# Self-attention softmax in a transformer kernel: per-group exponentials replaced by one per unit, with the maxima added by TensorE and the normalising on GpSimd

## What was changed

In both self-attentions: the value halves (`sv`) are no longer split; VectorE alone writes them as fp32, adding the bias where there is one. VectorE takes the negated maxima, TensorE adds them to the scores in PSUM by an fp32 product of the identity with the maxima spread over 512 columns (`ad`), ScalarE takes one exponential over all 512 columns, VectorE sums the groups and takes the reciprocals (`an`), GpSimd multiplies (`nm`). The turned probabilities stay fp32, written by one ScalarE copy, with a buffer of their own for the second tile, and `ap` is one fp32 product where three bf16 passes were. START, FIRST, SECOND and SPLITS are redrawn; SPLITS has more capitals (A, D), whose low half VectorE makes, not GpSimd. The scratch memory set aside for dynamic DMA shrinks to 1024.

```diff
 SPLITS = """   (all rows redrawn; the first)
-wo0_1=dddD wq0_1=dadd wq0_2=ddDd wo0_0=aaad wo0_3=adda wo0_2=Daad wq0_3=DDdA a0_wq=dDdd wk1=addd a0_wk=dddD a0_wv=Dddd wv1=aada a0_wo=aadd up0=DdaA
+wo0_1=ddaD wq0_1=ADdd wq0_2=aDAD wo0_0=daad wo0_3=adda wo0_2=aDAa wq0_3=AaAd a0_wq=dAdd wk1=adad a0_wk=dAdA a0_wv=aDaD wv1=aada a0_wo=Addd up0=dADA
 FIRST = """    (all rows redrawn; the attention's)
-sq/0 ev xn1/1 sk/0 ev busy/3 ev xt1/1 as/0 ev sq/1 as/2 am/0 ev ax/0 am/1 ax/1 sk/1 busy/3 busy/2 an/0 am/2 am/3 an/1 busy/2 ev at/0 ax/2 busy/1 sv/0
-ev an/2 as/4 at/1 busy/2 ax/3 an/3 am/4 sv/1 at/2 ax/4 am/5 as/6 ev an/4 vc/0 at/3 ev ax/5 ax/6 am/6 an/5 am/7 ap/0 at/4 an/6 at/5 ev ax/7 an/7 ap/1
+stat1/1 sq/0 ev xn1/1 nm/0 sk/0 xt1/1 ev as/0 as/2 sq/1 am/0 ad/0 ev sk/1 ev ad/1 ax/0 am/1 am/2 ev sv/0 ad/2 ax/1 an/0 am/3 nm/1 ax/2 an/1 ax/3 an/2
+am/4 at/0 nm/2 nm/3 an/3 as/4 ax/4 ad/3 sv/1 ev am/5 ax/5 at/1 ev at/2 ad/4 ad/5 an/4 as/6 am/6 ev busy/2 at/3 nm/4 ad/6 ev ev am/7 nm/5 nm/6 an/5 ev
+ev nm/7 an/6 ev ap/0 ad/7 ax/6 ax/7 an/7 at/4 ap/1 ev ev ev ev at/5 at/6 ao/0 ev vc/0 stat2/0 ev ev xn2/0 at/7 vc/1 ap/2 ap/3 ev ev xt2/0 ev ev ao/1
 SECOND = """   (all rows redrawn; the attention's)
-add4/1 wclamp o/3.6.1 stat4/1 ev xn4/1 sk/0 ev sq/0 rk/0 ev xt4/1 rq/0 wtern sq/1 ev sk/1 mk/0 mq/0 as/0 ev am/0 ev am/1 rk/1 warm/2 ax/0 ax/1 ev an/0
-rq/1 ev as/2 mk/1 am/2 mq/1 busy/2 an/1 am/3 ax/2 sv/0 at/0 as/4 am/4 an/2 an/3 ax/3 ev at/1 sv/1 ev at/2 ax/4 am/5 at/3 busy/1 am/6 an/4 ax/5 ax/6
-as/6 an/5 ev am/7 an/6 ap/0 ap/1 at/4 ev at/5 an/7 ax/7 busy/1 ev at/6 warm/1 at/7 ao/0 ev stat5/0 ap/2 ap/3 ev ev warm/0 ao/1 z/0 zs/0 quant/0 qt/0
+o/3.4.1 ev o/3.7.1 add4/1 o/3.6.1 wscale sq/0 wclamp ev stat4/1 ev busy/1 | ev xn4/1 rk/0 xt4/1 rq/0 sq/1 mk/0 ev mq/0 ev ev am/0 sk/1 as/0 am/1 rk/1
+wtern ev ad/0 ax/0 rq/1 ad/1 nm/0 ev ev am/2 nm/1 an/0 as/2 mk/1 ax/1 am/3 ad/2 an/1 ev mq/1 ax/2 ev nm/2 sv/0 ad/3 ax/3 an/2 busy/1 sv/1 as/4 ax/4
+at/0 an/3 am/4 at/1 nm/3 ax/5 ad/4 am/5 as/6 an/4 ev am/6 busy/2 ad/5 at/2 ev at/3 an/5 ev ad/6 am/7 ap/0 ev nm/4 at/4 ap/1 ev nm/5 ax/6 ax/7 ad/7 ev
+an/6 nm/6 nm/7 ev at/5 ev ev an/7 ao/0 ev stat5/0 at/6 at/7 ap/2 ap/3 ev ev ev z/0 ao/1 zs/0 quant/0 qt/0 ev stat5/1 ev z/1 y1/0 ev zs/1 gelu/0 busy/1
...
-        vx = sb("vx", [P, NT, 2, 2, GROUPS, 2 * HD], BF16)
+        vx = sb("vx", [P, NT, 2, GROUPS, 2 * HD])
+        spT1 = sb("spT1", [P, 2, KC, 2, P])
-        sc, spT = cv([SLOTS, GROUPS // 2, L], F32), cv([2, 2, KC, 2, P])
+        sc, spT = cv([SLOTS, GROUPS // 2, L], F32), [cv([2, KC, 2, P], F32), spT1]
...   GpSimd
+                elif k == "nm":
+                    at = j.A % SLOTS
+                    pool.wait_ge(sm["as_inv"], j.A + 1)
+                    pool.tensor_tensor(sc[:, at], sc[:, at], sinv[:, at].unsqueeze(2).to_broadcast([P, GROUPS // 2, L]), ALU.mult).then_inc(sm["as_norm"], 1)
...   ScalarE
-                elif k == "sv":
-                    for src, dst in self_values(j, HI):
-                        ins = act.activation(dst, src, ACT.Copy)
                 elif k == "ax":
-                        act.wait_ge(sm["as_max"], j.A + 1)
-                    for i in range(n, GROUPS // 2):
-                        ins = act.activation(sc[:, j.A % SLOTS, i], group_scores(j)[:, i], ACT.Exp,
-                                             bias=smax[:, j.A % SLOTS, i:i + 1], accum_out=ssum[:, j.A % SLOTS, i:i + 1])
+                    act.wait_ge(sm["as_sub"], j.A + 1)
+                    act.activation(sc[:, j.A % SLOTS].rearrange("p g k -> p (g k)"), self_scores[:, j.h], ACT.Exp).then_inc(sm["as_exp"], 1)
                 elif k == "at":
-                    if j.t and j.h == 0:
-                        act.wait_ge(sm["proj_full"], attended[j.a, 1])
                     act.wait_ge(sm["at_full"], j.A + 1)
-                    act.activation(turned_probs(j, HI), turned_bank(j), ACT.Copy).then_inc(sm["at_hi"], 1)
+                    act.activation(turned_probs(j), turned_bank(j), ACT.Copy).then_inc(sm["at_free"], 1)
...   VectorE
                 elif k == "sv":
-                        dve.tensor_tensor(q32[:, 2, :], proj[j.F % 2], bv_row, ALU.add).then_inc(sm["v32_ok"], 1)
-                    for (src, lo), (_, hi) in zip(self_values(j, LO), self_values(j, HI)):
-                        ins = dve.tensor_tensor(lo, src, hi, ALU.subtract)
+                    dve.wait_ge(sm["proj_full"], j.F + 1)
+                    for to, src, bias in self_values(j):
+                        ins = dve.tensor_copy(to, src) if bias is None else dve.tensor_tensor(to, src, bias, ALU.add)
                 elif k == "an":
+                    dve.wait_ge(sm["as_exp"], j.A + 1)
+                    dve.tensor_reduce(ssum[:, at], sc[:, at], AX.X, ALU.add).then_inc(sm["as_sum"], 1)
+                    dve.wait_ge(sm["as_sum"], j.A + 1)
                     dve.reciprocal(sinv[:, at], ssum[:, at]).then_inc(sm["as_inv"], 1)
-                    dve.tensor_tensor(sc[:, at], sc[:, at], sinv[:, at].unsqueeze(2).to_broadcast([P, GROUPS // 2, L]), ALU.mult).then_inc(sm["as_norm"], 1)
-                elif k == "at":
-                    dve.tensor_tensor(turned_probs(j, LO), turned_bank(j), turned_probs(j, HI), ALU.subtract).then_inc(sm["at_free"], 1)
...   TensorE
+                elif k == "ad":
+                    pe.wait_ge(sm["as_max"], j.A + 1)
+                    pe.matmul(self_scores[:, j.h], identf, smax[:, j.A % SLOTS].unsqueeze(2).to_broadcast([P, GROUPS // 2, L]),
+                              start=False, stop=True, skip_group_check=True).then_inc(sm["as_sub"], 1)
                 elif k == "ap":
-                            for i, (s, m) in enumerate(PASSES):
-                                for r in range(KC):
-                                    mm = pe.matmul(ps[32 * r:32 * r + 32, ...], vx[:, j.b // 2, s, j.b % 2, at, :],
-                                                   spT[:, j.b % 2, m, r, x, e * L:(e + 1) * L], start=i == 0, stop=i == 2, ...)
+                            for r in range(KC):
+                                mm = pe.matmul(ps[32 * r:32 * r + 32, ...], vx[:, j.b // 2, j.b % 2, at, :],
+                                               spT[j.b // 2][:, j.b % 2, r, x, e * L:(e + 1) * L], start=True, stop=True, ...)
```

More of the change, by code:

```diff
@@ L307 @@
+fe=Addd up1=ddad fc2=DdaA down0=adAD down1=dAAA wq1_00=addd wq1_10=aadA wq1_01=AaDd wq1_20=AdAd wo1_00=DdDD wq1_11=aadA wq1_21=daAa wo1_01=dAAD
+wq1_30=addd wo1_10=dddd wq1_31=Adad wo1_11=dADa wo1_20=dada wo1_21=dAdd wo1_30=dAdd wo1_31=dddd a1_wkv=adDa a1_wq=dada a1_wo=Daad
 """
 START = """
-wq0_0 wk0/3.act.pool wk0/0.act.pool warm0/12 xt/0 stat/0 xt/1 stat/1 xn/0 xn/1 wk0/1.act.pool wk0/2.act.dve warm0/2 ctx/0.act.dve ev ctx/1.act.dve
-ctx/2.act.dve kc/0 ctx/3.act.pool ev wv0/2.act.pool ev kl/0 ev q/2 wv0/0.act.pool wv0/1.act.dve q/1 ev ev q/0 wv0/3.act.dve ev
+stat/0 xn/0 xt/0 stat/1 wk0/3.act.pool wk0/0.act.pool ev xn/1 wk0/1.act.pool ctx/0.act.dve wk0/2.act.dve ctx/1.act.dve warm0/2 ctx/2.act.dve warm0/12
@@ L311 @@
+xt/1 ctx/3.act.pool kc/0 ev kl/0 wv0/2.act.pool ev q/0 ev wq0_0 wv0/0.act.pool q/2 ev wv0/1.act.dve q/1 ev wv0/3.act.dve ev
 """
 FIRST = """
-o/2.0.01 o/2.3.01 o/2.2.01 | o/2.1.01 | o/3.1.0 o/3.0.0 | | o/3.3.0 add1/0 o/3.2.0 o/3.1.1 stat1/0 o/3.0.1 o/3.3.1 add1/1 o/3.2.1 xn1/0 xt1/0 stat1/1
-sq/0 ev xn1/1 sk/0 ev busy/3 ev xt1/1 as/0 ev sq/1 as/2 am/0 ev ax/0 am/1 ax/1 sk/1 busy/3 busy/2 an/0 am/2 am/3 an/1 busy/2 ev at/0 ax/2 busy/1 sv/0
-ev an/2 as/4 at/1 busy/2 ax/3 an/3 am/4 sv/1 at/2 ax/4 am/5 as/6 ev an/4 vc/0 at/3 ev ax/5 ax/6 am/6 an/5 am/7 ap/0 at/4 an/6 at/5 ev ax/7 an/7 ap/1
@@ new lines @@
+am/4 at/0 nm/2 nm/3 an/3 as/4 ax/4 ad/3 sv/1 ev am/5 ax/5 at/1 ev at/2 ad/4 ad/5 an/4 as/6 am/6 ev busy/2 at/3 nm/4 ad/6 ev ev am/7 nm/5 nm/6 an/5 ev
+ev nm/7 an/6 ev ap/0 ad/7 ax/6 ax/7 an/7 at/4 ap/1 ev ev ev ev at/5 at/6 ao/0 ev vc/0 stat2/0 ev ev xn2/0 at/7 vc/1 ap/2 ap/3 ev ev xt2/0 ev ev ao/1
+ev up0/0 f/0 ev h0/0 stat2/1 ev ev up1/0 ev xn2/1 ev e/0 ev ev g/0 h1/0 ev xt2/1 ev routed/0 ev ev fc2/0 f/1 ev up0/1 ev ev up1/1 e/1 h0/1 ev ev
+down/0 h1/1 y/0 ev g/1 ev yx/0 down/1 stat3/0 routed/1 xn3/0 ev fc2/1 xt3/0 ev kc/0 vl/0 y/1 yx/1 ev stat3/1 ev xn3/1 ev vc/2 xt3/1 ev ev ev kl/0 ev
@@ L319 @@
+kl/1 ev
 """
 SECOND = """
[L321 to L324 removed]
@@ L325 @@
-as/6 an/5 ev am/7 an/6 ap/0 ap/1 at/4 ev at/5 an/7 ax/7 busy/1 ev at/6 warm/1 at/7 ao/0 ev stat5/0 ap/2 ap/3 ev ev warm/0 ao/1 z/0 zs/0 quant/0 qt/0
-ev busy/1 stat5/1 ev warm/2 y1/0 z/1 ev busy/3 warm/1 zs/1 gelu/0 qt/1 quant/1 ev y1/1 y1b/1 warm/0 ev gelu/1 ev gelub/1
+o/2.3.0 o/2.0.01 | o/2.2.01 o/2.6.1 | o/2.7.0 o/2.1.01 | ev o/2.4.0 ev o/2.6.0 o/3.1.0 o/3.0.0 o/2.5.0 | o/3.2.0 o/3.3.0 o/3.6.0 busy/2 o/3.5.0
+o/3.7.0 ev o/3.4.0 ev o/2.7.1 add4/0 | o/2.4.1 | o/2.3.1 stat4/0 o/2.5.1 xn4/0 | xt4/0 o/3.2.1 o/3.1.1 wmag o/3.0.1 ev ev o/3.5.1 o/3.3.1 wsum sk/0
@@ L327 @@
+quant/1 qt/1 ev y1/1 ev y1b/1 ev ev gelu/1 gelub/1
 """
@@ L385, in plan_step @@
     elif name == "sv":
```

(88 more changed lines are left out.)

23 lines of the change are left out of this document (1 added, 22 removed).

## What the kernel has to compute

```python
x = x + _L0_xattn_ref(_layernorm(x), ctx_4096, ...)       # 16 heads of 96, 4 KV heads
x = x + _L0_attn_ref(_layernorm(x), Wq, bq, Wk, bk, Wv, bv, Wo, bo)
x = x + _L0_ffn_ref(_layernorm(x), ...)                   # squared ReLU + routed experts
x = x + _L1_xattn_ref(_layernorm(x), ctx_4096, ...)       # 32 heads of 128, 4 KV heads
x = x + _L1_attn_ref(_layernorm(x), Wq, Wk, Wv, Wo)
x = x + _L1_ffn_ref(_layernorm(x), W, b)                  # ternary weights, GELU
...
def _L0_attn_ref(x, ...):     # B, L, D, H = 32, 64, 512, 32; HD = 16
    scores = jnp.einsum('bhqd,bhkd->bhqk', q, k) / math.sqrt(hd)
    att = jax.nn.softmax(jnp.where(causal, scores, -jnp.inf), axis=-1)
    out = jnp.einsum('bhqk,bhkd->bhqd', att, v)
    return out.transpose(0, 2, 1, 3).reshape(b, l, d) @ Wo.T + bo
def _L1_attn_ref(resid, ...): # the same with 8 KV heads, rotary q and k, no biases
```

## Where the time went without the edit

| | before |
|---|---|
| time, median of 3 runs | 484.79 us (482.68 to 485.28) |
| span of the profiled execution | 482.4 us (slowest core; the cores 478.2 to 482.4) |
| TensorE busy | 394.6 us (82%), 3621 products |
| VectorE busy | 307.9 us (64%), 696 instructions |
| ScalarE busy | 295.6 us (61%), 916 instructions |
| GpSimd busy | 159.7 us (33%), 154 instructions |
| HBM traffic | 43.24 MB read, 0.52 MB written, mean 91 GB/s |

### Profiler output for the unedited kernel

One profiled execution on the slowest core, in us unless ns is written; L12 is line 12 of the kernel. 1 busy time (PEld: TensorE's weight loads), 2 busy tenths in 40 slices (PEclk: granted clock), 3 DMA queues, 4 the chain that ended last, 5 costly groups with the idle time before them and its releaser, 6 DMA issues.

```text
span 482.4 us, 11131 instructions; the slowest of 8 cores (478.2 to 482.4 us)
## 1 busy us (share of the span) xinstructions
PE 394.6 (82%) x3621; PEld 267.0 (55%) x3621; DVE 307.9 (64%) x696; ACT 295.6 (61%) x916; POOL 159.7 (33%) x154
## 2 busy tenths in 40 slices
PE   3769889988588937779968897799999999785775
PEld 1355657754276423567447585586687664464432
DVE  3653667676656865465656568678677566668665
ACT  2345988774337893353243587877787765569821
POOL 3300351065723211442533340147256314400011
PEclk8598999999979966899989999999999999997598
DMA  7509505333421022222222222224223411000001
GB/s 215 195 11 299 128 1 181 149 113 151 154 88 46 2 88 88 88 88 90 71 98 94 89 90 90 86 89 176 88 92 130 143 42 79 1 1 3 1 2 46
DMA packets 8137, 44.49 MB, mean 92 GB/s; under 512 B 1040, under 2 KB 1424, under 8 KB 3984
## 3 DMA queue, kind: packets, MB, share of 16 engines
q1 hardware_dynamic: 8080, 43.77, 27.0%
HBM read 43.24 MB, written 0.52 MB: 91 GB/s over the span
## 4 chain that ended last, share of the span: by engine, by line
PE 49%; ACT 20%; DVE 14%; issue 11%; DMA 2%; POOL 1%; SPq 1%; DVEq 1%; ACTq 0%; POOLq 0%
PE banks L1376 35%; ACT area L1086 5%; PE banks L1471 3%; ACT area L999 3%; PE banks L1493 3%; DMA stage<-w_ctx 2%; DVE area L1181 2%; DVE ring L1145 2%; PE banks L1505 2%; DVE halves L1196 2%; ACT area L1021 2%; PE banks L1520 1%; ACT halves L1015 1%; ACT area L1006 1%; ACT vx L1071 1%
## 5 line engine op out<-in xcount | busy, mean ns | idle before, releaser
L963 POOL TENSOR_TENSOR ring<-stage,ring 128x512 bf16<-128x512 f32 (+4 forms) x114 | 129.9, 1149 | 238.0 <-DVE ring L1145 174.7
L1376 PE MATMUL banks<-xT,ring 128*128 128x128 bf16 (+1 forms) x972 | 85.4, 247 | 8.1 <-DVE xT L1181 4.9
L1376 PEld LDWEIGHTS banks<-xT,ring 128*128 128x128 bf16 x972 | 74.3, 101 | 17.9 <-issue 10.8
L1376 PE MATMUL banks<-ring,area 128*128 128x512 bf16 (+1 forms) x324 | 80.4, 396 | 2.6 <-DVE area L1181 2.3
L999 ACT ACTIVATE area<-banks 128x256 bf16<-128x256 f32 (+5 forms) x100 | 42.9, 429 | 33.7 <-PE banks L1376 22.1
L1196 DVE SCALAR_TENSOR_TENSOR halves<-area,small,halves 128x192 bf16<-128x192 f32 x96 | 40.4, 462 | 21.8 <-ACT halves L1015 21.7
L1376 PEld LDWEIGHTS banks<-ring,area 128*128 128x128 bf16 (+1 forms) x324 | 32.1, 101 | 37.6 <-issue 9.8
L1181 DVE TENSOR_TENSOR area<-banks,area 128x256 bf16<-128x256 f32 (+3 forms) x76 | 33.0, 435 | 26.8 <-ACT area L999 15.3
L1021 ACT ACTIVATE area<-banks 128x768 bf16<-128x768 bf16 x48 | 38.9, 810 | 18.1 <-PE banks L1493 18.0
L1145 DVE CAST ring<-stage 128x512 bf16<-128x512 f32 (+3 forms) x91 | 44.0, 493 | 0.0
L1015 ACT ACTIVATE halves<-area,small 128x192 bf16<-128x192 f32 x96 | 38.3, 450 | 8.5 <-DVE small L1192 8.5
(11 more groups left out here) (172 smaller groups left out, 672.2 us busy)
## 6 DMA issues: line engine op xcount, KB each, us to landing
stage<-w_wq SPq DMA_DIRECT2D x8, 1024.0 KB, 4.9
stage<-w_wo SPq DMA_DIRECT2D x8, 1024.0 KB, 4.9
ring<-w_wq SPq DMA_DIRECT2D x4, 768.0 KB, 9.0
stage<-w_wo SPq DMA_DIRECT2D x3, 768.0 KB, 14.6
stage<-w_a_wq SPq DMA_DIRECT2D x2, 1024.0 KB, 7.8
stage<-w_a_wo SPq DMA_DIRECT2D x2, 1024.0 KB, 5.1
stage<-w_up SPq DMA_DIRECT2D x2, 1024.0 KB, 4.9
stage<-w_down SPq DMA_DIRECT2D x2, 1024.0 KB, 4.8
```

The lines of the kernel that those rows point to most:

```text
L963: pool.tensor_tensor(split(j.c, LO, j.cols), staged(j.c, j.cols), split(j.c, HI, j.cols), ALU.subtract).then_inc(sm["lo_pool"], 1)
L1376: mm = pe.matmul(ps, stat(s), mov(m), start=first and n == 0, stop=last and n == 2, skip_group_check=True)
```

## A guess before measuring

The prediction took ScalarE to bound the self-attentions: 24 us of exponentials and 5 us of value copies leave, 11 us of new steps return, so 485 falls by 18 to 467 us, with 458 to 477 us holding it 8 times in 10.

## On the chip

The edit saved 2.9% of the run time.

| | before | after |
|---|---|---|
| time, median | 485.03 us (482.68 to 485.28) | 470.38 us (468.89 to 472.01) |
| ratio | | 0.9709, 95% interval 0.9674 to 0.9745 |
| span of the profiled execution | 482.4 us | 468.8 us |
| TensorE busy | 394.6 us (82%) | 393.8 us (84%) |
| VectorE busy | 307.9 us (64%) | 298.5 us (64%) |

The account below looks back on a forecast made before the run.

Parts of the forecast that it names:

- ScalarE sets the pace: Both self-attentions: ScalarE is the limit, its eight exponentials with eight accumulator reads costing 4.8 us a unit, 77 us for sixteen.
- 29 us leave the path, 11 come back: Both self-attentions: at most about 29 us leave the path, new steps put back about 11 us, net -18 us.
- the second term: New steps of the sixteen self-attention units: about 0.7 us a unit put back on the path, 11 us.
- 24 less 11, 13 us: Self-attention units: 24 us of the chain on the exponentials' line leave, 11 us return for the new steps.
- 5 us off for ScalarE's copies of the values: Self-attention value copies: 1% of the chain, 5 us, leaves the path as these copies go.
- TensorE becomes the limit: Early first self-attention: TensorE, already busy 8.71 of 10 us, becomes the limit; little of 4.8 us a unit turns into full gain.
- The redrawn orders counted as nothing: Redrawn orders of the rest of the kernel: counted as nothing, with a few us of spread.
- The way to the other side: Self-attentions: GpSimd's multiplies queue behind weight subtractions, TensorE waits; 30 us return against 29, 489 us; chance of slower 0.03.

## Looking back

### Why the prediction was right, and where it was not

The prediction said 467 us (458 to 477), 18 us less, with some 8 us in the first attention and 10 in the second. It came to 470.38 us, 14.65 us less: 5.5 us in the first, 7.5 us in the second. The number is near, and in part by luck: it was added up from the new operations alone, and these gave nothing without the redrawn orders, which the prediction counted as nothing.

**The main cause.** Each of the sixteen units of the two self-attentions had eight exponentials with eight accumulator reads on ScalarE, 4.8 us, where one of 0.59 us now stands, and every engine's order was redrawn to fit the cheaper steps. With the eight put back into the otherwise new kernel (their bias and accumulation in place of TensorE's add and VectorE's sum) it took 480.5 us, so 10 of the 14.65 us are gone without the merged exponential. The new kernel without the add took 468.3 us, 12 us less than with the eight. But this holds only in orders drawn for it: the new operations in the old orders took 483.4 and 483.8 us, no faster than before, and the new orders with the old operations 502.9 us. Neither part gains alone, so the 14.65 us cannot be shared out between them. Nor is the exponential all that counts in the new orders: of the 32.5 us that the new operations gain there (502.9 to 470.4), 22.4 us came without it, from the fp32 values and turned probabilities and the multiply on GpSimd together. Of these only the multiply was tried by itself, in the new kernel, where it was worth 7.4 us on GpSimd; what the fp32 values and the fp32 turned probabilities gave is open.

**ScalarE sets the pace: right, but not alone.** It was busy for 9.91 and 10.00 us in the stretches of 10 us that were read; after the change for 4.69 and 5.03. In the second attention as a whole it went from 35.97 of 53.00 us to 19.65 of 45.00. But with the new operations in the old orders it had only 19.99 us to do there as well, and the stage still took 52.1 us: relieving ScalarE was needed and did not suffice. Its fixed cost is what goes. The Trainium skill, page ScalarE: Activation LUTs, section Rules for kernel authors, budgets about 0.3 us for an instruction whose bias is a [128,1] operand and 0.83 ns an element. By it 64 columns would take 0.35 us, as an estimate, and the trace agrees: the small exponentials, which have such a bias, took 0.353 us in the first attention. The merged exponential is given no bias and took 0.594 us, less than the 0.73 us that the rule would give for 512 columns with one. The read behind each small exponential, 247 ns, comes on top in the trace.

**29 us leave the path, 11 come back: the second term was too small.** The difference between 29 and the measured 14.65 us is 14 us, some 3 us more. The runs show in which part: eight exponentials for one, with the add and the sum that this needs, were worth 10.1 us in the new orders, where the sum had 24 less 11, 13 us; all the rest gave 4.5 us, where it had 5. The chain shows what the new steps hold of it (the kernel after, 131 to 202 us and 410 to 456 us, then the kernel before, 130 to 200 us):

```profile
by line: PE banks L1325 36.2%; issue 9.3%; PE banks L1520 7.3%; PE banks L1512 5.0%; DVE vx L1227 4.2%; ACT area L1029 3.2%; PE banks L1504 3.2%; ACT area L1033 3.0%; DVE area L1185 2.9%; DVE small L1231 2.8%; PE banks L1546 2.7%; DVE small
by line: issue 13.9%; PE banks L1520 11.2%; DVE area L1216 6.6%; PE banks L1486 5.8%; PE banks L1325 5.6%; PE banks L1537 5.4%; PE banks L1512 5.4%; DVE small L1231 4.7%; DVE small L1236 4.3%; PE banks L1546 4.0%; PE banks L1504 3.5%; ACT a
...
by line: PE banks L1376 25.3%; ACT area L1086 16.8%; issue 11.7%; ACT area L1095 4.2%; ACT vx L1071 3.8%; ACT area L1036 3.3%; PE banks L1585 3.1%; ACT area L1040 3.0%; ACT area L999 2.4%; PE banks L1434 2.2%; DVE vx L1259 2.0%; DVE area L1
```

The adds alone (L1520) hold 7.3% of 71 us and 11.2% of 46 us, together 10.3 us, nearly all that was put back for every new step. And the prediction took 5 us off for ScalarE's copies of the values and put nothing back; VectorE now writes them alone, in fp32, and these writes (L1227) stand in the chain of the first attention with 3.0 us, where VectorE's halves (L1259) had 1.4 us. Such shares are not yet prices, as the next step shows, so how the 3 us divide stays open.

**TensorE becomes the limit: right by its busy time, wrong about what a product there costs.** It was busy for 60.52 of 70.80 us in the first attention of the new kernel. Yet with the sixteen adds left out (1.09 us each, 10 us of the chain) the kernel took 468.3 us, at most some 2 us less: the ratios to the kernel before, 0.9684 (0.9603 to 0.9765) and 0.9709 (0.9674 to 0.9745), do not differ beyond their intervals. TensorE's granted clock was then 0.82 in the second attention, not 0.96, its other products ran longer (an instruction of the turn 421 ns at the median there, not 272), and it stood before GpSimd for 3.4 us in the first. A share of the chain is not the price of a step where its absence slows the rest. The change itself went the other way: from before to after TensorE's busy share rose from 74% to 85% in the first attention and from 72% to 80% in the second, and its clock from 0.82 and 0.81 to 0.89 and 0.96. The Trainium skill, page TensorE: Matmul & The Clock Gate, section What's actually happening, says that the slow state is the default and activity releases it. The two kernels agree with that: in each attention the one with the busier TensorE has the higher clock. How many of the 14.65 us the clock gave was not separated.

**The redrawn orders counted as nothing: wrong, and the step that failed.** They cost the old operations 18 us and are the condition for the gain of the new ones. A unit used to go TensorE, VectorE, ScalarE, VectorE, TensorE, ScalarE, VectorE; it now goes TensorE, VectorE, TensorE, ScalarE, VectorE, GpSimd, TensorE, ScalarE. Less work, but the turn is the seventh step and no longer the fifth, and each engine takes its jobs in the written order. In the old orders the last scores of the second attention stand behind two turns in TensorE's queue and end up 5.7 us later in the stage than in the new ones (32.6 and 26.9 us), and the last turn 4.5 us later (41.8 and 37.3 us). The first tile's output product, which fills TensorE in the new orders while the last units pass through the other engines, comes only behind the last turn in the old ones, and the rest of the stage takes 10.3 us, not 7.7. The new steps were put into the old orders in one way only, so a lighter repair of the old orders is not ruled out. Two other readings were tried. Without the old orders' products that compute nothing the kernel in the old orders still took 482.8 us, so they had not hidden the gain. With only the division of the weight splits and the start taken back, the four cores of the new kernel with a granted clock of 0.948 to 0.959 spanned 462.9 to 470.7 us, against 463.9 to 468.8 us with the new ones, so the orders of the jobs carry most. Which of the many moves matter was not tried.

**The way to the other side, GpSimd's multiplies in TensorE's way: did not come.** The prediction's way to a loss (489 us) was that the multiplies queue behind GpSimd's weight subtractions and TensorE waits for each. The multiply takes 1.07 us, near the 1.15 us that was estimated from the subtractions, but in the new orders it is done ahead of need: in the new kernel no wait of TensorE in either attention is for GpSimd. Put back on VectorE, the 0.7 us step cost 7.4 us (477.8 us), and TensorE's adds then wait 5.4 us for VectorE's maxima in the second attention, not 1.7. The Trainium skill, page GPSIMD Engine Reference, section 4.1 Engine selection, advises VectorE for adding and multiplying elementwise, GpSimd being about twice as slow with two inputs. These traces have it 1.4 to 1.6 times as slow (1.07 us against the 0.69 to 0.77 us that VectorE took for the same multiply before), and as the whole stage goes, the slower engine was the faster choice.

### What to carry to other kernels

When an engine does many small instructions on one tile, price the merged instruction, but then ask in how many queues a unit now stands and draw the orders anew: here the cheaper operations in the old orders gave nothing. Judge such a change with both parts, and test it with a two-by-two (operations, orders), since neither alone tells the sign. Before counting a step's share of the chain as its price, look at the granted clock: taking work from a TensorE that is short of it can slow what is left.

### What the runs showed of the hardware beyond that

- An fp32 product of 512 columns ran as two overlapping instructions of 592 ns at the median, 1.09 us for both, and an instruction of the turn (128 fp32 columns) took 272 ns at the median in the second attention after, at a granted clock of 0.96, against a mean of 387 ns in the second attention before, at 0.81.
- Leaving out 8.7 us of TensorE's work in the second attention shortened its busy time by 1.9 us on the slowest core and by 3.2 us in the median of the cores; the granted clock went from 0.96 to 0.82 on the slowest core.
- One merged exponential of 512 columns took 594 ns; one of 64 columns 353 ns and 247 ns more to read its accumulator.
